# Row phase of a Fourier block: layer-norm of eight images shared by three engines, third staging buffer

### What does this kernel compute?

```python
# block 0: layer-norm over the channels, 2-D FFT, block-diagonal complex layer, inverse FFT, MLP
xn = _layernorm(x, norm1_w, norm1_b)                      # mean, var over 192 channels
xf = jnp.fft.rfft2(xn, axes=(1, 2), norm='ortho')
o1 = relu(einsum('bhwni,hwnio->bhwno', xf, w1c) + b1c)    # per frequency, 8 blocks of 24x24, complex
xs = jnp.fft.irfft2(o1, s=(h, w), axes=(1, 2), norm='ortho')
x = xs + residual + gelu(_layernorm(xs) @ mlp_w1 + mlp_b1) @ mlp_w2 + mlp_b2
# block 1: layer-norm, eight steps h = g * (h @ A) + (1 - g) * u, layer-norm, MLP
```

### What does the change do?

GpSimd normalises images 3 and 7 of each slab, after the reciprocal, with a `tensor_scalar` (subtract mean, multiply by 1/std). VectorE keeps images 0, 1, 2, ScalarE 4, 5, 6. TensorE's third-image waits are put on the new semaphore `normed_p`. The transformed rows go round three buffers (`d1`) instead of two; the third lies in slab 2 of X, which holds nothing in this phase.

```diff
-        xn, d1 = slab[0:2], slab[2:4]
+        xn, d1 = slab[0:2], slab[2:4] + other[2:3]
+        DR = len(d1)
...
-        f1_out = [sem(f"f1_out{s}") for s in range(2)]
+        f1_out = [sem(f"f1_out{r}") for r in range(DR)]
...
+        BY_V, BY_A, BY_P = (0, 1, 2), (4, 5, 6), (3, 7)
...
 # gpsimd, behind the issues of the x loads
+            for k in range(TPB):
+                s = k % 2
+                pool.wait_ge(recip, 2 * k + 1)
+                passed(pool, rows_done, 4 * (k - 1))
+                for b in BY_P:
+                    nc.gpsimd.tensor_scalar(xn[s][:, b, :], xt[k][:, b, :], mvb[s][:, b, 0:1], rs[s][:, b:b + 1],
+                                            ALU.subtract, ALU.mult).then_inc(normed_p, 1)
...
 # scalar
-                for b in range(B // 2, B):
+                for b in BY_A:
...
                     if n == 0:
-                        passed(act, f1_out[s], 16 * (k // 2))
-                    nc.scalar.activation(d1[s][:, 2 * q:2 * q + 2, :],
+                        passed(act, f1_out[k % DR], 16 * (k // DR))
+                    nc.scalar.activation(d1[k % DR][:, 2 * q:2 * q + 2, :],
...
-                act.dma_start(F1[:, k, :], d1[k % 2].rearrange("p b c -> p (b c)")).then_inc(f1_out[k % 2], 16)
+                act.dma_start(F1[:, k, :], d1[k % DR].rearrange("p b c -> p (b c)")).then_inc(f1_out[k % DR], 16)
...
-            for s in range(2):
-                act.wait_ge(f1_out[s], 16 * TPB // 2)
+            for r in range(DR):
+                act.wait_ge(f1_out[r], 16 * len(range(r, TPB, DR)))
...
 # vector
-                passed(dve, normed, TPB // 2 * (k - 1))
-                held(nc, dve, scratch, normed_a, TPB // 2 * (k - 1))
+                passed(dve, normed, len(BY_V) * (k - 1))
+                passed(dve, normed_p, len(BY_P) * (k - 1))
+                held(nc, dve, scratch, normed_a, len(BY_A) * (k - 1))
...
-                for b in range(B // 2):
+                for b in BY_V:
...
 # tensor
-                    pe.wait_ge(normed if q < 2 else normed_a, TPB // 2 * k + 2 * (q % 2) + 2)
+                    by, others = (normed, BY_V) if q < 2 else (normed_a, BY_A)
+                    pe.wait_ge(by, len(others) * k + (2 if q % 2 == 0 else len(others)))
+                    if q in (1, 3):
+                        pe.wait_ge(normed_p, len(BY_P) * k + (2 if q == 3 else 1))
```

More of the change, by code:

```diff
@@ L312, in fourier @@
         stats, aggr, eps_in, rooted, recip, normed = (sem(n) for n in ("stats", "aggr", "eps_in", "rooted", "recip", "normed"))
-        normed_a, rows_done, d1_done = sem("normed_a"), sem("rows_done"), sem("d1_done")
-        f1_out = [sem(f"f1_out{s}") for s in range(2)]
+        normed_a, normed_p = sem("normed_a"), sem("normed_p")
+        rows_done, d1_done = sem("rows_done"), sem("d1_done")
+        f1_out = [sem(f"f1_out{r}") for r in range(DR)]
         d2_in = [sem(f"d2_in{s}") for s in range(2)]
```

### What does the profiler show before the change?

How to read it: one execution, slowest core, us unless ns; L and a number is a source line. 1 busy time by engine, 2 the same in 40 slices (tenths; PEclk the granted TensorE clock), 3 DMA queues, 4 the chain that set the end, 5 groups by cost and what they waited for, 6 DMA issues and landing times. The chain is left out here.

```text
span 1134.6 us, 26019 instructions
## 1 busy us (share of the span) xinstructions
PE 1046.9 (92%) x9298; PEld 827.3 (73%) x9298; DVE 821.9 (72%) x2102; ACT 719.1 (63%) x1325; POOL 345.5 (30%) x365
## 2 busy tenths in 40 slices
PE   4579999996999999998899999999998899999998
PEld 2278888882888888887555755655655688889997
DVE  7555546545788878888597699699698776666665
ACT  4556556646667776666766666665644567666665
POOL 2060111212322222332267167166267111111110
PEclk9879999998899999999999999999998899999999
DMA  9688899957600000001000000000000011011111
GB/s 295 218 171 175 160 168 194 167 120 175 137 0 0 0 0 0 0 0 28 22 1 1 1 1 1 1 1 1 1 1 1 1 28 28 22 23 24 28 28 42
DMA packets 141386, 64.24 MB, mean 57 GB/s; under 512 B 116992, under 2 KB 136096, under 8 KB 141296
## 3 DMA queue, kind: packets, MB, share of 16 engines
q1 hardware_dynamic: 134344, 38.31, 17.6%
q0 software_dynamic: 4096, 11.39, 4.0%
q10 hardware_dynamic: 2864, 13.40, 3.3%
HBM read 44.21 MB, written 12.58 MB: 50 GB/s over the span
## 5 line engine op out<-in xcount | busy, mean ns | idle before, releaser
L1133 PE MATMUL L_conv_ps<-w2hl,L_conv_hhi 128*128 128x384 f32 x768 | 225.6, 362 | 0.0
L941 ACT ACTIVATE L_conv_hf<-L_conv_ps,L_conv_b 128x512 f32<-128x512 f32 x192 | 131.9, 687 | 138.3 <-PE L_conv_ps L1114 136.2
L1133 PE MATMUL L_conv_ps<-w2hl,L_conv_hlo 128*128 128x192 f32 x768 | 188.1, 252 | 0.0
L895 POOL TENSOR_TENSOR X<-X,L_conv_b 128x192 f32 (+1 forms) x128 | 74.0, 609 | 361.1 <-DVE L_conv_hlo L1015 331.5
L1250 POOL TENSOR_TENSOR sc_lo<-XS,sc_hi 128x512 fp32r<-128x512 f32 x96 | 142.4, 1498 | 112.5 <-ACT sc_hi L1326 112.5
L1015 DVE TENSOR_TENSOR L_conv_hlo<-L_conv_hf,L_conv_hhi 128x512 fp32r<-128x512 f32 x192 | 129.8, 691 | 57.2 <-ACT L_conv_hhi L950 56.0
L1133 PEld LDWEIGHTS L_conv_ps<-w2hl,L_conv_hlo 128*128 128x128 f32 x768 | 146.3, 191 | 0.1
L1133 PEld LDWEIGHTS L_conv_ps<-w2hl,L_conv_hhi 128*128 128x128 f32 x768 | 144.4, 188 | 0.1
L1326 ACT ACTIVATE sc_hi<-XS 128x512 fp32r<-128x512 f32 x144 | 87.4, 629 | 80.0 <-DVE XS L1391 27.5
L662 PE MATMUL psF<-spectrum,X 100*24 100x64 f32 x4352 | 128.4, 290 | 6.9 <-issue 3.9
L662 PEld LDWEIGHTS psF<-spectrum,X 100*24 100x24 f32 x4352 | 121.3, 121 | 16.5 <-issue 16.0
(11 more groups left out here) (157 smaller groups left out, 2156.8 us busy)
## 6 DMA issues: line engine op xcount, KB each, us to landing
X<-in_L_conv_w SPq DMA_DIRECT2D x136, 144.0 KB
rows_spectrum<-XS ACTq DMA_DIRECT2D x8, 768.0 KB, 4.8
d<-rows_spectrum ACTq DMA_DIRECT2D x8, 768.0 KB, 5.4
X<-in_x SPq DMA_DIRECT2D x32, 192.0 KB, 4.3
out<-X SPq DMA_DIRECT2D x60, 96.0 KB, 2.3
XS<-d POOLq DMA_DIRECT2D x48, 96.0 KB, 4.6
XS<-in_x POOLq DMA_DIRECT2D x4, 768.0 KB, 9.2
X<-in_x POOLq DMA_DIRECT2D x4, 768.0 KB, 15.7
```

The costliest lines, as they stand in the source:

```text
L895: nc.gpsimd.tensor_tensor(X[:, GT * i + k, :], X[:, GT * i + k, :], b2[:, :], ALU.add).then_inc(biased if XS is None else based, 1)
L941: nc.scalar.activation(hf[:, m % 3, :], ps[:, RB + m % 2, :], gelu, bias=b1[:, m:m + 1]).then_inc(act1, 1)
L1133: mm = pe.matmul(o, x, w, start=(m == 0 and n == 0), stop=(m == MT - 1 and n == 1), skip_group_check=True)
```

### What were the times without the change?

| | |
|---|---|
| median of 3 runs | 1137.35 us (1134.83 to 1138.25) |
| the profiled execution, span | 1134.6 us |
| TensorE matmul busy over the span | 1046.9 us (92%) |
| VectorE, ScalarE, GpSimd busy | 821.9 us (72%), 719.1 us (63%), 345.5 us (30%) |
| last store of the row phase issued | 51.70 us after the start |
| read back of the spectrum rows issued | 56.54 us |
| first column DFT on TensorE | 60.99 us |

### What was expected?

VectorE was taken to set the row phase's pace, with all later work hanging on the stores. Pace 2.2, stall 2.66 and last slab 0.46 made 5.3 us, less 1.2 given back: 1133.2 us, range 1129.8 to 1138.0.

### Faster or slower?

The kernel needs nearly the same time, 0.3% less.

| | before | after |
|---|---|---|
| median of 15 runs each | 1137.35 us | 1133.64 us |
| ratio, 95% interval | | 0.997 (0.996 to 0.9981) |
| profiled execution, span | 1134.6 us | 1131.6 us |
| first statistics instruction | 8.02 us | 8.50 us |
| last store of the row phase issued | 51.70 us | 47.01 us |

The account below looks back on a forecast made before the run.

Parts of the forecast that it names:

- The pace: Row phase: with one image fewer, VectorE's time per slab falls from 4.47 to about 4.16 us; seven cycles save 2.2 us.
- The stall: Near 40 us ScalarE waited 3.16 us for a store; three buffers recover the 2.66 us VectorE lost at the reciprocal.
- The last slab: ScalarE's normalising of the last slab falls from 1.86 us by a quarter, 0.46 us, ahead of the last products.
- What is given back to the DMA engines: Same stores and weight pieces must fit in about 18 us, so last stores land later; 1.2 us given back.
- GpSimd's price: GpSimd's two images take 1.2 us, judged from a 0.61 us addition, less than ScalarE's three at 0.46 us each.
- The way to the slower side: GpSimd at 1.5 us an image stretches the row-phase cycle to about 5.6 us, giving 1145 us; over 0.3% slower: 0.11.
- The sum: Whole kernel: gains of 5.3 us less 1.2 us given back make 4.1 us, so 1133.2 us.

### Why the prediction came true, and where it erred

**The main cause, shown.** The kernel became faster, 1137.35 to 1133.64 us, because the row phase at its start became 5.17 us shorter, 43.68 to 38.51 us, and all later work starts from its end: the first column DFT, the first product behind the row phase, came at 56.84 instead of 60.99 us. Two things did it. A wait of ScalarE for a store to land, 3.16 us, vanished with the third buffer: with the buffer alone, and the images divided as before, the row phase was 2.76 and 2.73 us shorter in two traces. The pace of VectorE fell from 4.47 to 4.18 us per slab and ScalarE's last normalising from 1.86 to 1.42 us, since GpSimd took two images of eight: beside the buffer this brought 2.41 us more (40.92 to 38.51). With the division alone, on two buffers, it brought 1.74 us, because the stall stayed and grew to 3.65 us.

**The pace** was predicted at 4.16 us, worth 2.2 us. It was 4.18, worth 1.99 us: from the first reciprocal to the last, 31.64 us with the buffer alone (12.24 to 43.88) and 29.65 us with the whole change (11.84 to 41.49). Right in kind, 0.2 us too high. From the third slab on VectorE had no idle time but the stall, so an image taken from it shortened the slab by the image's time.

**The stall** was predicted to be worth the 2.66 us that VectorE lost at the reciprocal, not ScalarE's wait of 3.16 us. It measured 2.76 us. Right: what counts of a wait is what it costs the engine that sets the pace.

What the prediction left out is why that store was late. Issued at 29.34 us, it took 9.7 us to land, and for part of that time the DMA engines had little to do in the kernel before:

```profile
32.25:34.25 2.00, 1.23 (x4) 0.34 (x3) 1.97 (x14) 1.23 (x5) 0.00 (x0) 1.00 0.13 37
```

The last two numbers are the DMA engines' busy share, 0.13, and the GB/s that they moved. Two loads of 96 KB into four partitions each had been issued at 29.33 us, beside the store. In all eight traces these loads were issued beside that store, and it took 9.1 to 10.8 us. That they delay it is not shown: no run moves them. If they do, issuing them at another time might remove the stall without a third buffer. With three buffers the margin is thin: in the two traces of the changed kernel the store landed 0.9 and 0.6 us before ScalarE needed its buffer (28.21 + 10.0 against 39.07 us, 28.19 + 10.3 against 39.05).

**The last slab** was predicted at 0.46 us for ScalarE's quarter. From the last reciprocal to the last store it took 5.95 us with the buffer alone and 5.52 us with the whole change, 0.43 us less. The size is right, the path was not. The prediction had the saving ahead of the last products, as if they held the store up. With the whole change the products ended later, 4.82 us after the last reciprocal instead of 4.55 with the buffer alone, and the store still came sooner. What shortened was ScalarE's own queue: normalising, the copies of the slab before, its store, and the last four copies, which ran without a gap.

**What is given back to the DMA engines** was estimated at 1.2 us, with the same traffic in 18 us instead of 23. The last store took 5.53 us to its read-back instead of 4.84, 0.69 us more, and 1.03 us more in a second trace of the changed kernel. Counted from the last store to the first column DFT, so with the read-back, it was 0.54 and 1.44 us more (9.29 us before, 9.83 and 10.73 after). The estimate lies inside this scatter, and no run shows it closer. That the weight pieces beside the store lengthen its landing is shown: with them held back until the stores had landed, the last store took 3.32 us.

**GpSimd's price** was missed: 1.2 us was estimated for two images, from an addition of the same shape at 0.61 us, and it took 2.0 us, 1.01 us each. So "less than ScalarE's three" was wrong: in the last slab GpSimd was done 0.65 us after ScalarE (43.99 against 43.34 us). The price did not enter the sum, and it cost nothing: the one wait of TensorE for it, 0.27 us in the last slab, delayed no copy. The Trainium skill's GPSIMD Engine Reference, section 4.1 (Engine selection), puts GpSimd's one-input elementwise work at roughly line rate and two-input work at about half of VectorE's speed. This trace disagrees on the first: the operation with one tensor input took 1.01 us on GpSimd and 0.32 us an image on VectorE (0.95 us for three). On the second it is near: 0.61 us for GpSimd's addition, and 0.35 us for VectorE's two-input operation of that shape, which reads one input from PSUM.

**The way to the slower side** was wrong as a mechanism. It said that at 1.5 us an image the copies out of PSUM and the square root would wait behind GpSimd and stretch each slab to 5.6 us, for 1145 us in all. With each of GpSimd's operations done twice, 4.0 us a slab and so 2.0 us an image, the slab took 4.59 us, not 5.5 or more, and the kernel stayed at 1137.87 us beside 1139.80 us for the kernel before on that chip. TensorE did wait 1.77 us for GpSimd in the middle slabs, but the copies that ScalarE makes then belong to the slab before, and they and the square root waited for nothing there; so GpSimd has nearly a whole slab's time. What it does cost when late is the end of the last slab, 2.84 us there (TensorE's wait of 1.96 us and, behind it, six products at a granted clock of 0.66 instead of 1.00, 3.18 us instead of 2.17), and VectorE's speed where the two overlap, 0.41 us a slab.

**The sum** came to 1133.2 us and 1133.64 us was measured. Its precision is partly luck. From the first column DFT to the end, where the code of all is the same, the eight profiled executions took between 1073.6 and 1078.9 us, a scatter of 5.3 us, larger than the gain (4.8 us without the kernel whose weights were fetched later, which took longest). Only many runs show the difference in time; the row phase's length repeated within 0.03 us in the two kernels that were traced twice and shows it in one trace. The kernel before has one trace, and its stall hangs on when a store lands. It stays open how much of the 3.4 us belongs to the buffer and how much to the division: by its ratios the buffer alone was 5.0 us and, a second time, 1.4 us below the kernel before.

### What carries over to other kernels?

Find the engine without idle time in a stage, and count a stall by what that engine loses, not by the longest wait beside it. When a stage is made faster, look at the ring of buffers behind it: here two buffers would have cost part of what the new division won, since the stores land no sooner, and three had less than 1 us to spare. Where one store lands much later than the others, ask first what else was issued beside it. A helper engine may be slow, as long as it finishes within one tile's time and does not slow the engine that sets the pace; its delay is then paid once, at the last tile.

### What was not expected of the hardware?

- GpSimd's `tensor_scalar` with one tensor input and two per-partition scalars took 1.01 us for 128x192 float32, its `tensor_tensor` of that shape 0.61 us.
- VectorE's `tensor_scalar` and GpSimd's disturb each other where they overlap. In the kernel with GpSimd's work doubled, single VectorE instructions of that line took 0.36 to 0.59 us, median 0.48, against 0.37 us in the changed kernel:

```profile
L555 DVE TENSOR_SCALAR XS<-X,mvb,rs x12: 361/484/591, 33.6 to 45.0; 128x192 f32<-128x192 f32 x12
```

```profile
L553 DVE TENSOR_SCALAR XS<-X,mvb,rs x12: 368/374/399, 32.3 to 42.4; 128x192 f32<-128x192 f32 x12
```

  In the changed kernel the two start together only in the first and last slab; there GpSimd's pair took 2.2 instead of 2.0 us and VectorE's three 0.98 instead of 0.95 us. Beside VectorE's statistics instructions GpSimd kept its 2.0 us. The Trainium skill, Advanced Engine Details and Errata, section VectorE Performance Modes, says that GpSimd shares VectorE's second SBUF port and that the two block each other when VectorE runs in a mode with two ports. The trace agrees in that the overlap costs; which mode VectorE ran in, no row here shows.
- A 768 KB store to HBM was followed by the read-back that waits for it after 3.3 us with nothing beside it, and after 4.8 to 5.9 us in the six traces with weight pieces beside it.
